# Attention statistics: the exponentials of each head are halved on GpSimd before VectorE sums them

**Profiler page.** How to read it: one execution, slowest core, us unless ns; L and a number is a source line. 1 busy time by engine, 2 the same in 40 slices (tenths; PEclk the granted TensorE clock), 3 DMA queues, 4 the chain that set the end, 5 groups by cost and what they waited for, 6 DMA issues and landing times.

```text
span 546.7 us, 9410 instructions
## 1 busy us (share of the span) xinstructions
PE 454.0 (83%) x3402; PEld 370.5 (68%) x3402; DVE 394.1 (72%) x932; ACT 301.7 (55%) x565; POOL 84.6 (15%) x115
## 2 busy tenths in 40 slices
PE   2478788989898899889997989889988999696364
PEld 1347676777786778677876778677867787583253
DVE  6655656987869676978778886967697876549742
ACT  1335182677366836865566736683687557640831
POOL 4011001300240006000510024000600050003001
PEclk9959799999998999999999999899999999898677
DMA  5910000000010000000000000000000000000000
GB/s 151 290 44 20 0 2 1 20 1 1 1 31 1 1 1 0 29 0 0 0 29 0 0 0 29 0 0 0 2 11 1 1 2 11 0 1 1 0 11 10
DMA packets 14763, 9.62 MB, mean 18 GB/s; under 512 B 990, under 2 KB 13328, under 8 KB 14736
## 3 DMA queue, kind: packets, MB, share of 16 engines
q1 hardware_dynamic: 14736, 9.26, 5.7%
HBM read 8.20 MB, written 1.05 MB: 17 GB/s over the span
## 4 chain that ended last, share of the span: by engine, by line
issue 50%; PE 25%; DVE 11%; POOL 6%; ACT 5%; SPq 1%; DMA 0%; POOLq 0%; ACTq 0%; DVEq 0%
PE pair L609 6%; PE hid L542 2%; PE hid L544 2%; PE hid L543 2%; PE pair L618 1%; PE at L758 1%; POOL f_pow L513 1%; DVE slotsT_lo L1170 1%; ACT hT L863 1%; PE mix L764 1%; POOL x2b L495 1%; POOL r_pow L471 1%; PE ra L669 1%; PE at L723 1%; DVE h L1074 1%
## 5 line engine op out<-in xcount | busy, mean ns | idle before, releaser
L863 ACT ACTIVATE hT<-hid,vecs 128x256 f32<-128x256 f32 x256 | 103.8, 474 | 115.7 <-PE hid L544 115.6
L609 PE MATMUL pair<-hT,w 128*128 128x256 f32 x512 | 126.3, 392 | 3.4 <-DVE eo L1097 3.4
L609 PEld LDWEIGHTS pair<-hT,w 128*128 128x128 f32 x512 | 94.9, 194 | 31.3 <-issue 13.4
L542 PE MATMUL hid<-slotsT_hi,w_hi 128*128 128x256 f32 x256 | 81.3, 318 | 2.7 <-DVE slotsT_lo L1170 2.7
L544 PE MATMUL hid<-slotsT_hi,w_lo 128*128 128x256 f32 x256 | 73.2, 286 | 0.0
L543 PE MATMUL hid<-slotsT_lo,w_hi 128*128 128x256 f32 x256 | 73.2, 286 | 0.0
L542 PEld LDWEIGHTS hid<-slotsT_hi,w_hi 128*128 128x128 f32 x256 | 50.0, 195 | 11.9 <-issue 11.2
L508 POOL TENSOR_TENSOR f_pow<-f_pow_in,power 128x2 f32<-128x2 f32 x8 | 5.6, 699 | 311.3 <-DVE f_pow_in L1278 311.3
L543 PEld LDWEIGHTS hid<-slotsT_lo,w_hi 128*128 128x128 f32 x256 | 50.1, 196 | 0.2
L544 PEld LDWEIGHTS hid<-slotsT_hi,w_lo 128*128 128x128 f32 x256 | 49.6, 194 | 0.0
L1097 DVE COPY eo<-pair 128x512 f32<-128x512 f32 x32 | 21.9, 684 | 9.5 <-PE pair L618 9.4
(11 more groups left out here) (240 smaller groups left out, 952.9 us busy)
## 6 DMA issues: line engine op xcount, KB each, us to landing
exps<-in_L_ffn_w SPq DMA_DIRECT2D x4, 512.0 KB, 7.7
w<-in_L_ffn_w SPq DMA_DIRECT2D x4, 512.0 KB, 7.8
x_in<-in_x SPq DMA_DIRECT2D x8, 128.0 KB, 2.2
ctx_in<-in_ctx SPq DMA_DIRECT2D x8, 128.0 KB, 2.4
out<-res SPq DMA_DIRECT2D x8, 128.0 KB, 2.0
P<-in_L_ffn_fc_q SPq DMA_DIRECT2D x2, 256.0 KB, 4.1
P<-in_L_ffn_fc_scales SPq DMA_DIRECT2D x2, 256.0 KB, 4.7
PT<-in_L_ffn_slot_embeds SPq DMA_DIRECT2D x1, 256.0 KB, 3.0
```

Source lines behind the costliest of these rows:

```text
L542: pe.matmul(out, lhsT[0], rhs[0], start=True, stop=False)
L609: ins = pe.matmul(pair[:, TOK * k:TOK * k + TOK], w2[:, 2 * p + k, c, :], hT[:, p % 2, k, c, :], start=(c == 0), stop=(c == HC - 1))
L863: ins = act.activation(hT[:, e // 2 % 2, e % 2, c, :], hid[half][:, TOK * (c % 2):TOK * (c % 2) + TOK], ACT.Gelu, bias=vecs[:, C_B1 + HC * ...
```

**Timings so far.**

| | before |
|---|---|
| median of 3 runs | 546.61 us (546.02 to 549.83) |
| the profiled execution's own time | 548.5 us |
| its span | 546.7 us |
| PE (matmul) busy | 454.0 us (83%) |
| DVE (VectorE) busy | 394.1 us (72%) |
| ACT (ScalarE) busy | 301.7 us (55%) |
| POOL (GpSimd) busy | 84.6 us (15%) |
| e1 and e2 sums on DVE, L1224 and L1226 | 19.3 us each, 16 instructions each, 1208 and 1209 ns |

**Computes.**

```python
# x: (32, 64, 128); H, DK = 16, 8
x = x + decayed_sum(layernorm(x), ctx)               # first attention
x = x + soft_moe(layernorm(x))                       # 8 experts of 64 slots, exact gelu
qk = einsum('bhqd,bhkd->bhqk', Q, K)                 # (32, 16, 64, 64)
scores = qk / sqrt(dk)
mean_sim = scores.mean(axis=(-2, -1))
max_sim = scores.max(axis=-1).mean(axis=-1)
probs = softmax(scores, axis=-1)
entropy_proxy = var(probs, axis=-1, ddof=1).mean(axis=-1)
feats = stack([mean_sim, max_sim, entropy_proxy], axis=-1)
t = exp(clip(mlp(feats), LOG_T_MIN, LOG_T_MAX))[..., None]
x = x + linear(softmax(qk / (2.0 * t)) @ V)
x = x + ffn(x)                                       # dequantised weights
```

**Patch.** GpSimd adds the upper 32 of each head's 64 exponentials onto the lower 32, in place, for e1 and e2 of both tiles: four additions of 128x512 per group, each with a semaphore of its own. VectorE then waits for the halves and sums 32 values per head. The additions stand in GpSimd's stream at the same steps as the sums in VectorE's.

```diff
@@ gpsimd, attend @@
-                for _ in STEPS_AT["attend"][2:]:
+                yield
+                yield
+                yield
+                yield
+                for j in range(T):
+                    pool.wait_ge(s["e1_ready"], nth(g, T, j + 1))
+                    pool.tensor_tensor(e1[:, j, :, 0:S // 2], e1[:, j, :, 0:S // 2], e1[:, j, :, S // 2:S], ALU.add).then_inc(s["e1_half"], 1)
+                    pool.wait_ge(s["e2_ready"], nth(g, T, j + 1))
+                    pool.tensor_tensor(e2[:, j, :, 0:S // 2], e2[:, j, :, 0:S // 2], e2[:, j, :, S // 2:S], ALU.add).then_inc(s["e2_half"], 1)
+                    yield
+                for _ in STEPS_AT["attend"][8:]:
                     yield
@@ vector, attend @@
                 for j in range(T):
-                    dve.wait_ge(s["e1_ready"], nth(g, T, j + 1))
-                    dve.tensor_reduce(s1[:, j, :], e1[:, j, :, :], AX, ALU.add)
-                    dve.wait_ge(s["e2_ready"], nth(g, T, j + 1))
-                    ins = dve.tensor_reduce(s2[:, j, :], e2[:, j, :, :], AX, ALU.add)
+                    dve.wait_ge(s["e1_half"], nth(g, T, j + 1))
+                    dve.tensor_reduce(s1[:, j, :], e1[:, j, :, 0:S // 2], AX, ALU.add)
+                    dve.wait_ge(s["e2_half"], nth(g, T, j + 1))
+                    ins = dve.tensor_reduce(s2[:, j, :], e2[:, j, :, 0:S // 2], AX, ALU.add)
```

More of the change, by code:

```diff
@@ L319, in build @@
             V_up V_ready K_up KT_ready KM_ready x2b_ready y2_ready y2T_up y2T_ready Q_up QT_ready mean_ready
-            S_up Dm0_ready Dm1_ready e1_ready e2_ready stats_ready hid1_up hid1_ready hid2_up hid2_ready t_up zt_ready
+            S_up Dm0_ready Dm1_ready e1_ready e2_ready e1_half e2_half stats_ready hid1_up hid1_ready hid2_up hid2_ready t_up zt_ready
             inv_t_ready Dt_ready P_ready PT_up PT_dve PT_act av_up ao_ready aoT_up aoT_ready o_up x3_ready
```

**Forecast.** Bound by VectorE and TensorE in turns where the change acts. Seven overlapped groups at -2 to +3 us, likeliest about zero, and nothing gained in the last group gave 546.5 us, between 542.5 and 551.0 us.

**Effect.** Run time went up by 0.97%.

| | before | after |
|---|---|---|
| median | 546.32 us (544.18 to 549.83, 4 runs) | 551.99 us (550.77 to 555.11, 4 runs) |
| ratio, 95% interval | | 1.0097 (1.0055 to 1.0139) |
| the profiled execution's own time | 548.5 us | 552.49 us |
| its span | 546.7 us | 550.7 us |

The kernel became slower by about 1.0%: some 5.3 us by the ratio, 5.7 us between the medians. The prediction was 546.5 us, with 551.0 us as its upper end. A difference of 1 us between two profiles therefore says nothing of the time; ratios of the timed runs do, and the profiles show where a wait stands.

A forecast was written before the change was run, and what follows sets the result against it.

The forecast's parts named there:

- The cost of an addition: GpSimd's addition of 128x512 ahead of each sum: about 1.15 us, at most 1.46 us, estimated from its 128x256 and 128x2048 times.
- The shorter sum: Each VectorE sum of exponentials falls from 1.21 us to 0.68 us, 2.1 us of VectorE work per group.
- The steady group: TensorE idles 1.87 us for xnT_lo; that critical wait was to move by -0.3 to +0.45 us per group.
- Over seven overlapped groups: The steady group's change of xnT_lo's wait, taken over seven groups: -2 to +3 us, about zero in the likeliest case.
- In the last group ... nothing gained either: Last group, which nothing overlaps: four additions in series pace the sums at about the same 1.2 us each, no gain.
- The clock: TensorE's granted clock: the prediction has no term and no size for it.
- The way to a slower kernel that was named: GpSimd and VectorE hinder each other, xnT_lo held 0.7 to 1 us per group: 553 us; slower by over 1%: chance 0.10.

The follow-up runs named there:

- e1: Not a follow-up run here: a buffer of exponentials, 64 per head, which VectorE sums and, in the changed kernel, GpSimd first halves in place.

**Why the prediction was wrong.**

The change put GpSimd additions of 128x512 in front of VectorE's sums of exponentials. The prediction was no change, 546.5 us; the kernel took 551.99 us against 546.32 us, a ratio of 1.0097 (1.0055 to 1.0139). The main cause is that the additions stand in series ahead of the sums where VectorE would otherwise have summed at once: in group 0, the first of the eight of the pipeline, and in 6 and 7, the last two. VectorE's results come 0.6 to 1.0 us later there, 2.4 us in all, and where TensorE waits longer, more of the run stands at its low clock; the rest of the loss goes with that, though no run separates the two. With the halved sums in groups 0, 6 and 7 alone the kernel took 1.0084 (1.005 to 1.0119) of the time of before; with them in groups 1 to 5 alone 0.9961 (0.9928 to 0.9995).

- **The cost of an addition: right.** Estimated at about 1.2 us and at most 1.46 us from two GpSimd rows; it took 1.27 us. The shorter sum, forecast at 0.68 us, took 0.69 us. The Trainium skill, page "GPSIMD Engine Reference", section 4.1, says that a two-input elementwise operation is about twice as slow on GpSimd as on VectorE. The trace agrees: VectorE's two-input operation on 128x512 (eoT, with one input in PSUM) took 0.68 us, which makes the ratio 1.9.
- **The steady group: right.** The forecast was that xnT_lo, which TensorE waits for, would move by -0.3 to +0.45 us, about zero; it moved by -0.06 us, and TensorE's idle time went from 1.87 to 1.81 us. With the halved sums in groups 1 to 5 alone the kernel took 0.9961 (0.9928 to 0.9995) of the time of before.
- **"Over seven overlapped groups": this step failed.** These were to give -2 to +3 us, about zero. One steady group was read and taken for all seven. Group 0 has the same wait, but VectorE reaches the sums 0.9 us before the first addition is done, and TensorE's idle time grew from 1.50 to 2.09 us. In group 6 no routing runs beside the attention and TensorE waits for the variance itself; its sums ended 0.95 us later. Halved sums in group 0 alone cost 0.59% (0.25 to 0.93%), in group 6 alone 0.10% (-0.18 to 0.38%).
- **"In the last group ... nothing gained either": mis-sized.** The forecast was that four additions in series would pace the sums as before, at no cost. The pace was nearly right, 1.22 us per sum against 1.13 us before. But a chain has a first link too: the first sum waits for a whole addition, and the last for another. The first sum began 1.05 us later after its tile, three steps of the pace added 0.27 us, and the last, shorter sum gave back 0.52 us: the variance came 0.8 us later. With this group alone halved the kernel lost 0.49% (0.17 to 0.81%).
- **The clock: put at nothing, without a reason.** The later sums by themselves are 2.4 us, 0.4%. With groups 0, 6 and 7 halved the loss was 0.84% (0.5 to 1.19%), and group 0 alone and group 7 alone cost more than their waits too, group 7 only just. With the difference goes more time at 1.2 GHz: with the three groups halved the mean granted clock of the timed runs was 0.936, against 0.946 before, and the kernel before, among its own runs, took 3 to 4 us more for each 0.01. Behind the longer idle time in group 0 TensorE ran at a granted clock of 0.50, which cost 1.5 us in each of four profiles. In the last group, in one pair of profiles, it came back to 2.4 GHz more than 6 us later and lost 2.7 us, but profiles with unchanged sums had such long stretches as well. The Trainium skill, page "TensorE: Matmul & The Clock Gate", Part 1, says that a monitor of TensorE's activity sets the clock, that it knows two levels, and that idle time lowers it. The trace agrees: the granted clock stands at 1.00 or 0.50, and group 0's low stretch came behind the idle time of 2.09 us and not behind 1.50 us.
- **The way to a slower kernel that was named was the wrong one.** It was that GpSimd and VectorE hinder each other, with xnT_lo held up by 0.7 to 1 us. xnT_lo took 0.41 us beside an addition, as it did before, and with all 32 additions made but no sum waiting for them the kernel took 0.9975 (0.9939 to 1.0011) of the time of before. Its number, 553 us, was near the result for another reason. The Trainium skill, page "GPSIMD Engine Reference", section 8, names contention with VectorE instructions in a two-port mode or with two SBUF inputs. The trace agrees: the sums, with one input, took 1.21 us with and without an addition beside them, while the 128x4 product with two SBUF inputs that the prediction priced this way from took 0.88 to 0.95 us in each of the six groups where GpSimd was multiplying KM, and 0.29 us in group 0, where it was not.

What stays open: how much of the last group's loss at the clock is a rule of this kernel. Group 0's low stretch is found in four of four profiles. From the last group's first e1 to the end, six profiles with unchanged sums there took 37.8 to 41.3 us and four with halved sums 39.3 to 42.1 us, so the scatter is larger than the loss. Nor is it shown that the lower mean clock is the whole of what the later sums leave over. Filling group 6's idle time with spare matmuls took its low stretch away in both kernels and left the distance between them at 1.0%, so group 6's clock carries none of the loss that these runs resolve.

**What to carry to other kernels.**

Splitting a reduction between two engines pays where the second engine's part runs beside work of the first, not in front of it: with the whole of both sums pre-added, GpSimd's 1.27 us stood ahead of every sum and the kernel took 1.0097 (1.0055 to 1.0139), while with only the second of the two pre-added, beside the sum of the first, the kernel took 0.9947 (0.9917 to 0.9977) of the time of before. A steady group says nothing of the first and the last ones of a pipeline: read the waits there by themselves. And where TensorE's idle time grows, price the clock behind it as well as the wait.

**What the runs showed of the hardware.**

- Idle times of TensorE that differ by 0.6 us were followed by different clocks: behind 2.08 to 2.10 us in group 0 it ran at 1.2 GHz in four of four profiles, behind 1.49 to 1.80 us in none of seven. Behind the 1.87 us of later groups it did in some and not in others, and behind 2.01 to 2.02 us in group 5 in none of three, so the length of one idle time does not settle it.
- Thirteen matmuls of 128x512 that nobody reads, put into 3.2 us of idle time, made the unchanged kernel faster: 0.9966 (0.9943 to 0.9988).
- GpSimd's in-place addition of 128x512 took 1.27 us whether VectorE was reducing beside it or not, and VectorE's reductions didn't lengthen.
- VectorE's 128x4 product of two SBUF inputs was held beside GpSimd's 3.62 us multiplication: in the kernel before, in six groups, it took 0.88 to 0.95 us and ended within 0.02 us of GpSimd's end; in group 0, with GpSimd not multiplying, it took 0.29 us.
